# A graph layer and an expert FFN in one kernel: an FFN chunk in every second trip of the gather stage

**Profile.** The page is one execution under the profiler, slowest core; times in us unless marked ns, Lnnn a source line. Parts: engine busy times, 40 slices in busy tenths (PEclk is TensorE's granted clock), DMA queues, the critical chain, the costliest instruction groups (busy, mean ns, idle before and its releaser), DMA issues.

```text
span 1473.7 us, 33133 instructions
## 1 busy us (share of the span) xinstructions
PE 1107.4 (75%) x6813; PEld 800.6 (54%) x6814; DVE 889.8 (60%) x3823; ACT 477.2 (32%) x1362; POOL 911.9 (62%) x939
## 2 busy tenths in 40 slices
PE   0102777668889898888888888888888888877885
PEld 0002455446666666666665666666656666654553
DVE  4783555546666665666666666666666665654443
ACT  1331112123333333333333333333333333343442
POOL 3234777767777777777777777777776777600101
PEclk9999677879999999989999998999999999998998
DMA  6925778665665656565655556565555556511111
GB/s 218 319 105 174 240 236 281 225 221 153 175 178 159 181 161 177 157 185 149 178 164 163 168 148 178 141 183 156 169 166 149 165 150 175 137 37 44 36 47 34
DMA packets 126811, 238.78 MB, mean 162 GB/s; under 512 B 21263, under 2 KB 85126, under 8 KB 126792
## 3 DMA queue, kind: packets, MB, share of 16 engines
q0 software_dynamic: 55808, 160.87, 38.5%
q1 hardware_dynamic: 70984, 77.72, 16.1%
HBM read 207.46 MB, written 39.29 MB: 167 GB/s over the span
## 4 chain that ended last, share of the span: by engine, by line
PE 33%; DVE 18%; issue 17%; DVEq 15%; DMA 11%; POOL 2%; SPq 2%; ACT 1%; POOLq 0%; ACTq 0%
PE ps_q L684 12%; PE ps_h L751 9%; PE ps_a L742 7%; DMA ring<-parts_d,idx 5%; DVEq L1245 5%; DVE sel L995 3%; DMA b_b<-in_L_ffn_b 2%; PE ps_t L759 2%; DVEq L861 2%; DMA out<-ys,node_i 2%; DVE row L1108 1%; DVE row L1112 1%; DVE bn L1114 1%; DVE acc L1004 1%; PE ps_b L770 1%
## 5 line engine op out<-in xcount | busy, mean ns | idle before, releaser
L460 POOL DMA_INDIRECT ring<-parts_d,idx x784 | 756.2, 965 | 262.6 <-issue 181.5
L684 PE MATMUL ps_q<-ring,sel 128*128 128x256 bf16 x2928 | 476.7, 288 | 208.7 <-DVE sel L995 94.2
L684 PEld LDWEIGHTS ps_q<-ring,sel 128*128 128x128 bf16 x2928 | 255.3, 102 | 370.4 <-issue 213.4
L995 DVE SCALAR_TENSOR_TENSOR sel<-lane,block,dst_t 128x512 bf16<-128x512 bf16 x245 | 184.1, 751 | 121.9 <-issue 65.8
L770 PE MATMUL ps_b<-w_sb,hid_t 128*128 x864 | 231.0, 397 | 23.6 <-ACT hid_t L604 23.0
L751 PE MATMUL ps_h<-w_sb,hid_t 128*128 x432 | 211.5, 616 | 5.7 <-ACT hid_t L583 5.7
L1004 DVE TENSOR_TENSOR acc<-acc,ps_q 128x257 f32 x245 | 103.2, 421 | 161.3 <-issue 104.0
L770 PEld LDWEIGHTS ps_b<-w_sb,hid_t 128*128 128x128 f32 x864 | 150.1, 190 | 48.2 <-issue 33.6
L690 PE MATMUL ps_q<-ones_bf,sel 128*128 128x1 bf16 x976 | 167.5, 172 | 0.0
L742 PE MATMUL ps_a<-gw_sb,cat_t 128*128 128x256 f32 x416 | 131.1, 444 | 0.9 <-ACT cat_t L580 0.9
L604 ACT ACTIVATE hid_t<-ps_t,b_t 128x128 f32<-128x128 f32 x432 | 117.3, 383 | 30.5 <-PE ps_t L759 30.5
(11 more groups left out here) (180 smaller groups left out, 1309.5 us busy)
## 6 DMA issues: line engine op xcount, KB each, us to landing
w_sb<-in_L_ffn_w SPq DMA_DIRECT2D x32, 512.0 KB
ring<-parts_d,idx POOLq DMA_INDIRECT x784
disp_d<-row SPq DMA_DIRECT2D x1, 8450.0 KB
parts_d<-w_sb SPq DMA_DIRECT2D x6, 1344.0 KB, 5.8
xs<-disp_d SPq DMA_DIRECT2D x55, 130.0 KB
ys<-disp_d SPq DMA_DIRECT2D x55, 130.0 KB
b_b<-in_L_ffn_b SPq DMA_DIRECT2D x55, 128.0 KB
xb<-in_x SPq DMA_DIRECT2D x51, 128.0 KB
```

The costliest lines, as they stand in the source:

```text
L460: pool.indirect_dma_start(ring[:, (k % 2) * TQ + j, :], None, parts_d[:, :], bass.IndirectOffsetOnAxis(ap=idx[:, k * TQ + j:k * TQ + j + 1 ...
L684: mm = pe.matmul(ps[:, 0:D], sel[:, s, j, :], ring[:, (k % 2) * TQ + j, part * D:(part + 1) * D], start=(j == 0 and part == 0), stop=(j == ...
L995: dve.scalar_tensor_tensor(out=sel[:, s, :, :], in0=lane[:, :].rearrange("p (j m) -> p j m", j=1).to_broadcast((P, TQ, P)), scalar=block0[ ...
```

**Old kernel.**

| what | value |
|---|---|
| time, median of 3 | 1475.97 us (1475.28 to 1484.46) |
| the profiled execution | 1475.47 us, its span 1473.7 us |
| PE busy | 1107.4 us (75%) |
| DVE busy | 889.8 us (60%) |
| POOL busy | 911.9 us (62%) |
| gathers, L460 | 784, mean 965 ns |
| dispatches, L470 | 53 |
| result scatters, L478 | 55 |
| granted PE clock, 200 to 250 us (trips without a chunk) | 0.71 |
| granted PE clock, 700 to 800 us (trips with a chunk) | 0.98, PE busy 84.45 of 100 us |
| PE busy, 1410 to 1420.5 us (closing loop) | 9.07 of 10.5 us, clock 1.00 |

**Reference program.**

```python
# x: (6250, 256) fp32, src and dst: (100000,), sorted by dst
h = layernorm(x)
agg = segment_sum(h[src], dst, 6250) / max(degree, 1)
z = concat([h, agg]) @ gnn_weight                 # 512 -> 256
x = x + z / norm(z) + gnn_bias

h = layernorm(x)
probs = softmax(h @ gate_w + gate_b)              # 8 experts, the best one is taken
idx, prb = argmax(probs), max(probs)
pos = position of the token among those of its expert, in order
kept = pos < 977                                  # ceil(1.25 * 6250 / 8)
y = relu(h_e @ w1[e] + b1[e]) @ w2[e] + b2[e]     # 256 -> 1024 -> 256, fp32
x = x + y * prb * kept                            # y made finite first
```

**Change tried.** With PLAIN = 9, PAIRS = 20 and SHIFT = 21, trips 0 to 8 run no chunk. The other 40 gather trips form 20 pairs. In the first trip of a pair VectorE adds and GpSimd scatters the result of the chunk before; in the second the chunk is computed and the next one is chosen and loaded. Chunks are now counted by `u`, apart from the trip `t`. After the gather stage every trip has a chunk as before, with u = t - SHIFT, and the closing loop ends when all queues are empty. SyncE, ScalarE and VectorE follow the same plan; the diff is cut to its core.

```diff
 TRIPS = NQ // QS
 C0 = EX
+PLAIN = C0 + 1
+PAIRS = (TRIPS - PLAIN) // 2
+SHIFT = TRIPS - (C0 + PAIRS)
...
         @block.sync
...
             with sp.Fori(0, C0) as t:
-                trip(t, chunk=False, weights=True)
+                trip(t, weights=True)
+            with sp.Fori(C0, PLAIN) as t:
+                trip(t)
             load_xs(C0)
             load_ys(C0 - 1)
-            with sp.Fori(C0, TRIPS) as t:
+            with sp.Fori(0, PAIRS) as i:
+                t = sp.snap(i * 2 + PLAIN)
                 trip(t)
+                trip(t + 1, i + C0)
...
         @block.gpsimd
...
-            with pool.Fori(0, C0) as t:
-                trip(t, chunk=False)
-            with pool.Fori(C0, TRIPS) as t:
+            with pool.Fori(0, PLAIN) as t:
                 trip(t)
+            with pool.Fori(0, PAIRS) as i:
+                t = pool.snap(i * 2 + PLAIN)
+                trip(t, i + C0)
+                trip(t + 1)
...
             with pool.While(lambda: pool.snap(t_reg) < pool.snap(end)):
-                trip(pool.snap(t_reg), quads=False, prev=False)
+                trip(pool.snap(t_reg), pool.snap(t_reg) - SHIFT, quads=False, prev=False)
                 pool.reg_add(t_reg, t_reg, 1)
...
         @block.tensor
...
-                    if chunk:
-                        pe.wait_ge(y_read, c)
+                    if seen_by is not None:
+                        pe.wait_ge(y_read, seen_by)
...
-            with pe.Fori(0, C0) as t:
-                trip(t, chunk=False)
+            with pe.Fori(0, PLAIN) as t:
+                trip(t)
             pe.wait_ge(weights_in, 16 * EX * (KD + JF // 4))
-            with pe.Fori(C0, TRIPS) as t:
-                trip(t)
+            with pe.Fori(0, PAIRS) as i:
+                t = pe.snap(i * 2 + PLAIN)
+                trip(t, read=i + C0)
+                trip(t + 1, i + C0)
...
         @block.vector
...
-            def trip(t, quads=True, node=True, prev=True, chunk=True, next_node=True, next_known=None):
+            def trip(t, u=None, read=None, quads=True, node=True, prev=True, next_node=True, next_known=None):
...
-                chains(route(t) if prev else [], choose(t, whole=prev) if chunk else [])
+                chains(route(t) if prev else [], choose(u, whole=prev) if u is not None else [])
...
-                chains(result(t, node) if chunk else [],
-                       ([nothing] if chunk else []) + finish_row(t) if prev else [])
+                chains(result(t, read, node) if read is not None else [],
+                       ([nothing] if read is not None else []) + finish_row(t) if prev else [])
...
-            with dve.Fori(0, C0) as t:
-                trip(t, chunk=False)
-            with dve.Fori(C0, TRIPS) as t:
+            with dve.Fori(0, PLAIN) as t:
                 trip(t)
+            with dve.Fori(0, PAIRS) as i:
+                t = dve.snap(i * 2 + PLAIN)
+                trip(t, read=i + C0)
+                trip(t + 1, i + C0)
```

More of the change, by code:

```diff
@@ L231, in gnn_moe_layer, with chunks @@
         block = ctx.enter_context(nc.Block())
-        def chunks(t):
-            return t - (C0 - 1)
+        def chunks(u):
+            return u - (C0 - 1)
         @block.sync
@@ L320, in load_node, with load_xs, load_ys, trip @@
                 sp.dma_start(xb[0:rows, :], x[ds(b, rows), :]).then_inc(xb_in, 16)
-            def load_xs(t):
+            def load_xs(u):
                 sp.sem_inc(sp_turn, 1)
-                sp.load(code, ctab[0:1, ds(t, 1), :])
+                sp.load(code, ctab[0:1, ds(u, 1), :])
                 sp.dma_start(xs[:, :], disp_d[ds(sp.snap(code[0], min_val=0, max_val=EX * SLOTS), P), :]
                              ).then_inc(xs_in, 16)
-            def load_ys(t):
-                sp.load(code, ctab[0:1, ds(t, 1), :])
+            def load_ys(u):
+                sp.load(code, ctab[0:1, ds(u, 1), :])
                 first = sp.snap(code[0], min_val=0, max_val=EX * SLOTS)
                 e = sp.snap(code[1], min_val=0, max_val=EX - 1)
-                if not isinstance(t, int):
-                    sp.wait_ge(res_out, 16 * chunks(t))
+                if not isinstance(u, int):
+                    sp.wait_ge(res_out, 16 * chunks(u))
                 sp.dma_start(ys[:, :], disp_d[ds(first, P), :]).then_inc(ys_in, 16)
                 sp.dma_start(b2_b[:, :], b2[ds(e, 1), :].to_broadcast((P, D))).then_inc(ys_in, 16)
-            def trip(t, node=True, chunk=True, known=None, rows=P, next_known=None, next_rows=P, next_node=True,
+            def trip(t, u=None, node=True, known=None, rows=P, next_known=None, next_rows=P, next_node=True,
                      weights=False, prev=True):
@@ L352, in trip @@
                     load_weights(t, 1)
-                if chunk:
-                    sp.wait_ge(code_ready, chunks(t))
-                    sp.wait_ge(xc_ready, chunks(t))
+                if u is not None:
+                    sp.wait_ge(code_ready, chunks(u))
+                    sp.wait_ge(xc_ready, chunks(u))
                     if prev:
@@ L359, in trip @@
                         sp.wait_ge(x1_out, 16 * t)
-                    load_xs(t + 1)
-                    load_ys(t)
+                    load_xs(u + 1)
+                    load_ys(u)
             sp.wait_ge(qtab_ready, 2)
@@ L376, in _ @@
             with sp.While(lambda: sp.snap(t_reg) + 1 < sp.snap(last)):
-                trip(sp.snap(t_reg, min_val=TRIPS, max_val=TABW - 4))
+                trip(sp.snap(t_reg, min_val=TRIPS, max_val=TABW - 4), u=sp.snap(t_reg) - SHIFT)
                 sp.reg_add(t_reg, t_reg, 1)
-            trip(sp.snap(t_reg, min_val=TRIPS, max_val=TABW - 4), next_known=NB - 1, next_rows=LAST)
+            trip(sp.snap(t_reg, min_val=TRIPS, max_val=TABW - 4), u=sp.snap(t_reg) - SHIFT, next_known=NB - 1, next_rows=LAST)
             sp.reg_add(t_reg, t_reg, 1)
-            trip(sp.snap(t_reg, min_val=TRIPS, max_val=TABW - 3), known=NB - 1, rows=LAST, next_node=False)
+            trip(sp.snap(t_reg, min_val=TRIPS, max_val=TABW - 3), u=sp.snap(t_reg) - SHIFT, known=NB - 1, rows=LAST, next_node=False)
             sp.reg_add(t_reg, t_reg, 1)
-            trip(sp.snap(t_reg, min_val=TRIPS, max_val=TABW - 2), node=False)
+            trip(sp.snap(t_reg, min_val=TRIPS, max_val=TABW - 2), u=sp.snap(t_reg) - SHIFT, node=False)
             sp.reg_add(t_reg, t_reg, 1)
@@ L390, in _ @@
             with sp.While(lambda: sp.snap(t_reg) < sp.snap(end)):
-                trip(sp.snap(t_reg, min_val=TRIPS, max_val=NSLOTS - 3), node=False, prev=False)
+                trip(sp.snap(t_reg, min_val=TRIPS, max_val=NSLOTS - 3), u=sp.snap(t_reg) - SHIFT, node=False, prev=False)
                 sp.reg_add(t_reg, t_reg, 1)
-            sp.wait_ge(ys_in, 32 * (sp.snap(t_reg) - C0 + 1))
-            sp.wait_ge(xs_in, 16 * (sp.snap(t_reg) - C0 + 1))
+            sp.wait_ge(ys_in, 32 * (sp.snap(t_reg) - (SHIFT + C0 - 1)))
+            sp.wait_ge(xs_in, 16 * (sp.snap(t_reg) - (SHIFT + C0 - 1)))
             sp.sem_inc(sp_turn, 1)
@@ L472, in dispatch, with results @@
                     bounds_check=EX * SLOTS - 1, oob_is_err=False).then_inc(disp_out, 16)
-            def results(t):
-                pool.wait_ge(res_ready, chunks(t))
+            def results(u):
+                pool.wait_ge(res_ready, chunks(u))
                 pool.sem_inc(pool_turn, 1)
@@ L480, in results, with trip @@
                     bounds_check=N - 1, oob_is_err=False).then_inc(res_out, 16)
-            def trip(t, quads=True, prev=True, chunk=True, rows=P):
+            def trip(t, u=None, quads=True, prev=True, rows=P):
                 for k in range(QS):
@@ L488, in trip @@
                     dispatch(t, rows)
-                if chunk:
-                    results(t)
-            with pool.Fori(0, C0) as t:
-                trip(t, chunk=False)
-            with pool.Fori(C0, TRIPS) as t:
+                if u is not None:
+                    results(u)
+            with pool.Fori(0, PLAIN) as t:
                 trip(t)
+            with pool.Fori(0, PAIRS) as i:
+                t = pool.snap(i * 2 + PLAIN)
+                trip(t, i + C0)
+                trip(t + 1)
             pool.load([last], ends[0:1, 0:1])
@@ L498, in _ @@
             with pool.While(lambda: pool.snap(t_reg) < pool.snap(last) + 1):
-                trip(pool.snap(t_reg), quads=False)
+                trip(pool.snap(t_reg), pool.snap(t_reg) - SHIFT, quads=False)
                 pool.reg_add(t_reg, t_reg, 1)
-            trip(pool.snap(t_reg), quads=False, rows=LAST)
+            trip(pool.snap(t_reg), pool.snap(t_reg) - SHIFT, quads=False, rows=LAST)
             pool.reg_add(t_reg, t_reg, 1)
@@ L506, in _ @@
             with pool.While(lambda: pool.snap(t_reg) < pool.snap(end)):
-                trip(pool.snap(t_reg), quads=False, prev=False)
+                trip(pool.snap(t_reg), pool.snap(t_reg) - SHIFT, quads=False, prev=False)
                 pool.reg_add(t_reg, t_reg, 1)
```

(63 more changed lines are left out.)

**Forecast.** The prediction took GpSimd's floor to bound the gather trips and a serial chain to bound the closing loop's chunks. It summed 1476 - 44 + 214 = 1646 us, range 1622 to 1678 us.

**Effect.** Slower: a run takes 4.1% more time than it did.

| | before | after |
|---|---|---|
| median | 1476.12 us (10 runs) | 1539.04 us (10 runs) |
| ratio to before | | 1.0411, 95% interval 1.0386 to 1.0436 |
| span of the profiled execution | 1473.7 us | 1532.6 us |
| result scatters | 55 | 34 |
| PE busy | 1107.4 us (75%) | 985.5 us (64%) |

The change makes the kernel 63 us slower, and PE, DVE, ACT and POOL each have less to do than before (ACT 389.7 us after 477.2, POOL 899.2 after 911.9).

The account below looks back on a forecast made before the run.

Parts of the forecast that it names:

- minus 44 us in the gather stage: Gather stage: 40 us saved in 20 pairs at about 2 us each, plus 4 us for the ninth trip.
- All but perhaps one of the 21 chunks hold tokens, so the closing loop grows by 214 us: Closing loop: chunks removed from the gather stage return there, 20.5 x 10.44 = 214 us more.
- expert queues are filled by about one chunk a trip: Gather stage: the reason given why all but perhaps one of the 21 removed chunks hold tokens.
- The rival of the prediction: Closing loop: nearly all displaced chunks were empty, so it grows by few; 1420 us with none added; hardly a chance.
- 56 us for the pairs, the best case: Gather stage: a pair goes from 46.8 to 44.0 us at best, 2.8 us each, 56 us for 20.
- About 2 us saved in a pair, limited by GpSimd: Gather stage: trips can't fall below GpSimd's floor; about 2 us saved a pair, 40 us in all.
- GpSimd's sum of 21.3 us for a plain trip: Gather stage: GpSimd's gathers and dispatch take 21.3 us in a trip without a result scatter, 22.7 us with one.
- A less busy TensorE may be granted less clock: Gather stage: lighter trips may run at a lower clock (0.71 early, 0.98 later), so about 2 us saved a pair.
- The closing loop's 10.44 us a chunk: Closing loop: each chunk takes 10.44 us, a chain of one load, result arithmetic and one scatter, with nothing hidden.

Follow-up runs that it names:

- alternate_one_body: The change with its alternating trips, but VectorE's loop has one trip in its body, which branches on a register at two places; 1497.06 us, ratio 1.0105.
- dve_body_doubled: The kernel before, a chunk in every trip, with only VectorE's loop written out for two trips in each pass; 1473.41 us, ratio 0.994.
- change_moved_188: The change with 188 never executed one-element copies in VectorE's program ahead of the pair loop; 1445.23 us, ratio 0.9799.
- change_moved_200: The change with 200 never executed one-element copies in VectorE's program ahead of the pair loop; 1445.17 us, ratio 0.9792.
- change_code_moved: The change with 145 never executed one-element copies in VectorE's program ahead of the pair loop; 1541.67 us, ratio 1.0426.
- doubled_code_moved: The kernel before with VectorE's loop written out for two trips and 80 never executed copies ahead of it; 1580.84 us, ratio 1.0681.

**Why the prediction was wrong.**

The prediction was 1646 us, with a range of 1622 to 1678 us; measured were 1539.04 us against 1476.12 us before. Its direction came true by luck: the kernel is slower for a reason that the prediction did not have, and the chunks that it expected in the closing loop were not there. The sum was minus 44 us in the gather stage and plus 214 us in the closing loop.

**The main cause of the measured outcome.** The kernel is 4.1% slower because VectorE fetches its code again in every pass of the pair loop. Writing two trips into one loop made a pass of VectorE's loop 293 instructions long in the trace instead of 161, and where this loop lies in the program, instruction packets come in each pass. The trace shows 4.33 us at the loop's end in which VectorE waits for no semaphore (0.23 us before), and one instruction packet arrives in that gap. Over the whole run the instruction queue took 111 packets instead of 15, and the gaps at the 19 returns of the loop add up to 78.5 us. The proof is a version with the same executed instructions and 188 never executed copies ahead of the loop, which shift it: 18 packets, 0.27 to 0.30 us at each return, and 1445.23 us. With 145 such copies, which put the loop in another bad place (112 packets), it took 1541.67 us, so the copies themselves are no help. The fetch costs 94 us in 20 pairs, 4.7 us each; without it the change is 2% faster than before. The counterproof is the kernel before with VectorE's body doubled: 1473.41 us in one place, 1580.84 us when the loop is moved by 80 copies, with the same work.

**"All but perhaps one of the 21 chunks hold tokens, so the closing loop grows by 214 us" was wrong, and by the whole term.** All 21 were empty. The change has 34 result scatters instead of 55, ten chunks in the closing loop both before and after, and the queue of indirect transfers moved 160.85 MB instead of 160.87 MB. The step that failed was "expert queues are filled by about one chunk a trip": it took one block of 128 nodes in each trip for one chunk of kept tokens, though an expert keeps 977 tokens at most. The page before held the evidence. The 784 gathers of 128 rows of 1536 bytes are 154.14 MB of that queue's 160.87 MB. What is left, 6.73 MB, has to hold a dispatch of 1040 bytes and a result scatter of 1024 bytes for each kept token: at most 3260 tokens of 6250, about 26 full chunks for 55 result scatters. With 6250 kept tokens it would have been 12.9 MB. The prediction took the ten chunks of the closing loop as a sign that the gather stage was full of work too; in the gather stage only whole chunks of 128 rows are taken, and the parts are left for the closing loop. Routing the inputs by the formulas of the reference bears this out: two experts are full with 977 tokens each, 2890 tokens are kept in all, and they make 19 whole chunks and eight parts, so parts account for most of the ten.

**The rival of the prediction, that the displaced chunks are empty, was the truth, and was given "hardly a chance".** It was priced at 1420 us. Measured without the code fetch are 1445.23 us for the alternating order and 1434.93 us with all plain trips first. So the mechanism was right there, and the price 15 to 25 us too low: it took 56 us for the pairs, the best case, where the alternating order gained 27 us in 19 of them.

**"About 2 us saved in a pair, limited by GpSimd" was somewhat high.** Between the dispatches of trips 9 and 47 a pair took 47.5 us before and 46.1 us with the change in a place without the fetch, 1.4 us less: 27 us in 19 pairs, where 40 us were counted for 20. GpSimd's sum of 21.3 us for a plain trip was met within 0.3 us where all plain trips came first (21.6 us). The saving did not appear in the change itself, where a pair with the fetch took 51.1 us.

**"A less busy TensorE may be granted less clock" was right, and nearly harmless.** The plain trips that took 21.6 us ran in a stretch with a granted clock of 0.75, where TensorE was busy for 70.40 of 100 us; in the chunk part it was 86.66 us at 0.98. In the change, the clock of 700 to 800 us was 0.88 with the repeated fetch and 0.88 without it.

**The closing loop's 10.44 us a chunk was right** (10.36 us after), but multiplied by 20.5 chunks that did not exist.

**What the prediction did not consider at all was the length of the loop body and its place.** The diff writes two trips into the loop of every engine, and 94 us came from that on VectorE, in the place where its loop lay: 111 instruction packets against 18, and a gap at every return of the loop (4.33 us in the pass shown). Why some places do this and others don't was not shown.

**What to carry to other kernels.**

Before moving conditional work, find out how much of it is real: the bytes of a queue divided by the bytes of one full item tell how many items held data, and an instruction count doesn't (here 21 scatters fewer took 0.02 MB off the queue, where 21 full ones are 2.75 MB). When a change unrolls a loop, look at the instruction queue's line on the page, and in a window in the middle of the loop (76 packets in the change, none before), and at idle time at the loop's own line with no releaser (4.33 us here); if packets grow with the passes, shift the code or shorten the body before judging the idea by its time. A schedule that keeps one trip in each body (all plain trips first, 1434.93 us) gained 3%, and a pass of its loops on VectorE with a chunk stayed at 161 instructions.

**What was unexpected about the hardware.**

The cost depends on where the loop lies in VectorE's program: with 145 copies ahead of it the change took 1541.67 us and 112 instruction packets, and with 43 copies more 1445.23 us and 18 packets. The table has what the traces show. The instructions are VectorE's records from one branch back to the next, the packets are those of q14, and a return is the time between the branch back and the next record at the loop's line.

| run | copies ahead | instructions in a pass | packets | a return, us | time |
|---|---|---|---|---|---|
| before | 0 | 161 | 15 | 0.23 to 0.25 | 1476.12 us |
| alternate_one_body, its inner loop | 0 | 166 | 15 | 0.23 to 0.24 | 1497.06 us |
| dve_body_doubled | 0 | 321 | 19 | 0.30 to 0.31 | 1473.41 us |
| change_moved_188 | 188 | 293 | 18 | 0.27 to 0.30 | 1445.23 us |
| change_moved_200 | 200 | 293 | 19 | 0.28 to 0.31 | 1445.17 us |
| the change | 0 | 293 | 111 | 3.05 to 5.32 | 1539.04 us |
| change_code_moved | 145 | 293 | 112 | 3.45 to 4.07 | 1541.67 us |
| doubled_code_moved | 80 | 321 | 113 | 3.29 to 5.06 | 1580.84 us |

Passes of 293 instructions stand with 18 and 19 packets and with 111 and 112, and passes of 321 with 19 and with 113: the place decides, and not the length alone. The places in the expectations, with 351 and 379 instructions for these two loops, are counted in the compiled program; no trace shows them. The reading of them in the expectation of change_moved_188 was the author's estimate from six runs. It foretold the two with 188 and 200 copies, and a reading of eight runs is no proof: the rule behind the place was not shown.

Between two returns of the change's loop there are five instruction packets of 8192 bytes, one of them within the gap; over the run that is (111 - 15) / 20 = 4.8 packets a pass more, or (0.91 - 0.12) / 20 = 0.04 MB. A pass costs 4.7 us in the change (93.8 / 20) and 5.4 us with a chunk in each trip (107.4 / 20), of which the gap at the branch is 4.33 and 3.91 us in the passes shown, and 4.13 us in the mean of the change's 19 returns. Where the rest goes was not taken apart; the low clock behind the gap (0.57 in 1057 to 1062 us) may be part of it.
